# A two-layer graph attention kernel: the instruction orders of all five engines are changed

## The diff under test

The lists of calls of all five engines are put in another order, `RING_USERS` with them, and with some calls moved over the boundary of a turn (`exps(1, m2, 0, 0, 2)`, `high_o0T(m1, 0)` on ScalarE, `inverse_sums0(m1, 1)` on VectorE, `make_bias1(m2, 0)` on GpSimd). The calls and their work are the same. In TensorE's list the second graph's `attend(1, m4, 1)` and `attend(0, m1, 1)` come to stand behind `scores(1, m3, 1)`; the first graph's two stood one behind the other already. TensorE's and VectorE's parts in full, ScalarE's, GpSimd's and SyncE's cut:

```diff
 
 
 
-RING_USERS = ["pv0_0", "pv1_0", "g1_0", "ot_0", "v1_0", "wo_0", "v0_1", "xt0",
-              "xt1", "g1_1", "pv1_1", "v1_1", "ot_1", "g1_2", "pv0_1", "g0_0",
-              "g0_1", "g1_3", "wo_1", "g1_4", "g1_5", "g0_2", "x1t0", "g0_3",
-              "g0_4", "g0_5", "x1t1", "v0_0"]
+RING_USERS = ["g0_5", "pv0_0", "pv1_0", "g1_0", "ot_0", "wo_0", "g1_1", "v0_1",
+              "xt0", "g1_2", "xt1", "g1_3", "v1_0", "pv1_1", "pv0_1", "g0_0",
+              "g0_1", "g1_4", "g0_2", "wo_1", "g1_5", "v0_0", "ot_1", "g0_3",
+              "v1_1", "x1t0", "g0_4", "x1t1"]
 RING = 4
 assert len(RING_USERS) % RING == 0
 BANK = {name: i % RING for i, name in enumerate(RING_USERS)}
...
                 scores(0, n, 0, r)
                 project_qk(1, m2, 0, r)
                 transpose_out1(m4, 0, r)
+                project_out0(m1, 0, r)
+                project_qk(1, m2, 1, r)
+                project_v(0, n, 1, r)
+                transpose_x(p1, 0, r)
+                project_qk(1, m2, 2, r)
+                transpose_x(p1, 1, r)
+                project_qk(1, m2, 3, r)
                 project_v(1, m2, 0, r)
-                project_out0(m1, 0, r)
-                project_v(0, n, 1, r)
                 scores(1, m3, 1, r)
-                transpose_x(p1, 0, r)
-                transpose_x(p1, 1, r)
-                project_qk(1, m2, 1, r)
                 attend(1, m4, 1, r)
-                project_v(1, m2, 1, r)
-                transpose_out1(m4, 1, r)
-                project_qk(1, m2, 2, r)
                 attend(0, m1, 1, r)
-                scores(0, n, 1, r)
                 project_qk(0, p1, 0, r)
                 project_qk(0, p1, 1, r)
-                project_qk(1, m2, 3, r)
+                scores(0, n, 1, r)
+                project_qk(1, m2, 4, r)
+                project_qk(0, p1, 2, r)
                 project_out0(m1, 1, r)
-                project_qk(1, m2, 4, r)
                 project_qk(1, m2, 5, r)
-                project_qk(0, p1, 2, r)
+                project_v(0, p1, 0, r)
+                scores(1, m2, 0, r)
+                transpose_out1(m4, 1, r)
+                project_qk(0, p1, 3, r)
+                project_v(1, m2, 1, r)
                 transpose_x1(m1, 0, r)
-                project_qk(0, p1, 3, r)
-                scores(1, m2, 0, r)
                 project_qk(0, p1, 4, r)
+                transpose_x1(m1, 1, r)
                 project_qk(0, p1, 5, r)
-                transpose_x1(m1, 1, r)
-                project_v(0, p1, 0, r)
                 attend(0, n, 0, r)
                 attend(1, m3, 0, r)
 
...
                 n = Pair(r, off)
                 m4, m3, m2, m1, p1 = (n.plus(-4), n.plus(-3), n.plus(-2), n.plus(-1), n.plus(1))
 
-                inverse_sums0(m1, 1)
                 low_o0T(m1, 0)
                 negate(0, n, 0, (0, 1, 2, 3))
                 flip_probs(0, m1, 1)
                 add_residual0(m1, 0)
                 attention_out1(m4, 0)
-                values_out(1, m2, 0)
+                norm_input0(m1, 0)
                 values_out(0, n, 1)
+                low_xT(p1, 0)
+                norm_input1(m4, 0)
                 inverse_sums1(m3, 0)
-                flip_probs(1, m3, 0)
-                low_xT(p1, 0)
                 low_xT(p1, 1)
                 if is_peeled(r, off, -1):
                     low_weights(WO0)
+                flip_probs(1, m3, 0)
+                values_out(1, m2, 0)
                 negate(1, m3, 1, (0, 1, 2, 3))
-                attention_out1(m4, 1)
-                values_out(1, m2, 1)
-                norm_input0(m1, 0)
                 abs_max(n, 0)
                 inverse_sums0(n, 0)
                 low_o0T(m1, 1)
                 negate(0, n, 1, (0, 1, 2, 3))
                 flip_probs(0, n, 0)
-                norm_input1(m4, 0)
                 add_residual0(m1, 1)
+                flip_probs(1, m3, 1)
+                norm_input0(m1, 1)
+                values_out(0, p1, 0)
+                attention_out1(m4, 1)
+                negate(1, m2, 0, (0, 1, 2, 3))
                 inverse_sums1(m3, 1)
-                norm_input0(m1, 1)
-                flip_probs(1, m3, 1)
+                values_out(1, m2, 1)
+                norm_input1(m4, 1)
                 low_x1T(m1, 0)
-                negate(1, m2, 0, (0, 1, 2, 3))
                 low_x1T(m1, 1)
-                norm_input1(m4, 1)
-                values_out(0, p1, 0)
                 abs_max(n, 1)
+                inverse_sums0(n, 1)
 
             low_weights(WQ0, WK0, WV0)
 
...
                     load_adj0(p1)
                 spread_probs(0, m1, 1)
                 store(m5, 1)
+                load_adj1(m1)
                 spread_probs(1, m3, 0)
-                load_adj1(m1)
                 spread_probs(0, n, 0)
                 load_x(p2)
                 store(m4, 0)
...
             # ScalarE
-                high_o0T(m1, 0)
-                exps(1, m3, 0, 2, 4)
+                exps(1, m3, 0, 0, 2)
                 out1T_out(m4, 0)
-                exps(1, m3, 0, 4, 8)
+                exps(1, m3, 0, 2, 8)
-                exps(1, m3, 0, 8, 12)
+                exps(1, m3, 0, 8, 10)
+                exps(1, m3, 0, 10, 12)
+                high_o0T(m1, 1)
                 out1T_out(m4, 1)
-                high_o0T(m1, 1)
-                exps(1, m2, 0, 0, 2)
+                high_o0T(n, 0)
...
                 m4, m2, m1 = (n.plus(-4), n.plus(-2), n.plus(-1))
 
                 normalise0(m1, 1)
-                make_bias1(m2, 0)
+                residual1(m4, 0)
                 make_bias1(m2, 1)
-                residual1(m4, 0)
+                fold_scores0(n, 0)
+                inverse_std(1, m4, 0)
+                normalise0(n, 0)
                 residual0(n, r)
-                fold_scores0(n, 0)
                 inverse_std(0, m1, 0)
-                normalise0(n, 0)
+                make_bias1(m1, 0)
+                inverse_std(0, m1, 1)
                 residual1(m4, 1)
-                inverse_std(1, m4, 0)
-                inverse_std(0, m1, 1)
                 fold_scores0(n, 1)
                 inverse_std(1, m4, 1)
                 if is_peeled(r, off, 0):
...
```

More of the change, by code:

```diff
@@ L596, in body @@
                 m5, m4, m3, m2, m1, p1 = (n.plus(-5), n.plus(-4), n.plus(-3), n.plus(-2), n.plus(-1), n.plus(1))
-                high_o0T(m1, 0)
-                exps(1, m3, 0, 2, 4)
+                exps(1, m3, 0, 0, 2)
                 out1T_out(m4, 0)
-                exps(1, m3, 0, 4, 8)
+                exps(1, m3, 0, 2, 8)
                 qk_out(1, m2, 0, r)
-                exps(1, m3, 0, 8, 12)
-                norm_apply1(m5, 1)
-                exps(0, n, 0, 0, 6)
+                exps(1, m3, 0, 8, 10)
+                qk_out(1, m2, 1, r)
+                exps(1, m3, 0, 10, 12)
+                exps(0, n, 0, 0, 2)
                 high_xT(p1, 0)
+                qk_out(1, m2, 2, r)
                 high_xT(p1, 1)
@@ L609, in body @@
                     high_weights(WO0)
-                out1T_out(m4, 1)
[L611 to L615, removed]
-                high_o0T(m1, 1)
-                exps(1, m3, 1, 4, 6)
+                exps(0, n, 0, 2, 10)
+                norm_apply1(m5, 1)
+                qk_out(1, m2, 3, r)
+                exps(1, m3, 1, 0, 2)
+                exps(0, n, 0, 10, 12)
+                exps(1, m3, 1, 2, 4)
+                high_o0T(m1, 1)
+                out1T_out(m4, 1)
                 qk_out(0, p1, 0, r)
+                exps(1, m3, 1, 4, 8)
                 qk_out(0, p1, 1, r)
-                exps(1, m3, 1, 6, 12)
-                qk_out(1, m2, 3, r)
+                qk_out(1, m2, 4, r)
+                exps(1, m3, 1, 8, 12)
+                exps(0, n, 1, 0, 2)
+                qk_out(1, m2, 5, r)
                 norm_apply0(m1, 0)
-                qk_out(1, m2, 4, r)
-                exps(0, n, 1, 0, 4)
-                qk_out(1, m2, 5, r)
+                qk_out(0, p1, 2, r)
+                exps(0, n, 1, 2, 8)
+                norm_apply0(m1, 1)
+                qk_out(0, p1, 3, r)
+                exps(0, n, 1, 8, 10)
                 high_x1T(m1, 0)
[L627 to L630, removed]
+                exps(0, n, 1, 10, 12)
+                high_x1T(m1, 1)
                 norm_apply1(m4, 0)
                 qk_out(0, p1, 4, r)
-                high_x1T(m1, 1)
                 qk_out(0, p1, 5, r)
-                exps(1, m2, 0, 0, 2)
-                exps(0, n, 1, 8, 12)
+                high_o0T(n, 0)
                 if is_peeled(r, off, -1):
```

## The program it belongs to

```python
def layer0(x, adj):                       # bias = adj + adj
    q, k, v = x @ Wq.T, x @ Wk.T, x @ Wv.T + bv          # 12 heads of 32
    s = einsum('bqhd,bkhd->bhqk', q, k) * 384 ** -0.5 + 2 * adj
    p = nan_to_num(softmax(where(any(s != 0), s, -inf)))
    return einsum('bhqk,bkhd->bqhd', p, v) @ Wo.T + bo
def layer1(x, adj):
    q, k, v = x @ Wq + bq, x @ Wk + bk, x @ Wv + bv
    s = q k^T / sqrt(32) + beta * adj
    p = softmax(where(adj > 0, s, -9e15))
    return p v
x = layernorm(x + layer0(x, adj))
x = layernorm(x + layer1(x, adj))
```

## The kernel as it stood

| what | value |
|---|---|
| time, median of 3 (lowest, highest) | 2143.37 us (2141.89, 2144.39) |
| the profiled execution: its time, its span | 2141.5 us, 2139.7 us |
| granted TensorE clock, mean | 0.987 of full speed |
| PE busy | 2061.3 us, 96% |
| DVE busy | 1870.9 us, 87% |
| ACT busy | 1834.0 us, 86% |
| POOL busy | 1511.2 us, 71% |
| DMA share | 56.5% of 16 engines |
| chain that ended last | PE 86%, POOL 5%, issue 3%, DMA 3%, DVE 2% |

### One profiled run, no edit

The page is one execution under the profiler, slowest core; times in us unless marked ns, Lnnn a source line. Parts: engine busy times, 40 slices in busy tenths (PEclk is TensorE's granted clock), DMA queues, the critical chain, the costliest instruction groups (busy, mean ns, idle before and its releaser), DMA issues.

```text
span 2139.7 us, 86405 instructions
## 1 busy us (share of the span) xinstructions
PE 2061.3 (96%) x23808; PEld 1924.5 (90%) x23808; DVE 1870.9 (87%) x8452; ACT 1834.0 (86%) x7688; POOL 1511.2 (71%) x2059
## 2 busy tenths in 40 slices
PE   5799999999999999999999999999999999999984
PEld 4799999999999999999999999999999999999873
DVE  4588989999999999999999999999999899999875
ACT  4489888889889889889889889888988988988875
POOL 3667777777777777777777777777777777777663
PEclk9999999999999999999999999999999999999997
DMA  4255665665565565565565565556556556556454
GB/s 133 60 131 132 149 160 126 147 157 131 146 155 132 145 155 134 145 150 136 143 150 139 144 146 142 141 146 148 135 146 152 131 146 155 131 144 158 119 136 119
DMA packets 234654, 299.36 MB, mean 140 GB/s; under 512 B 26704, under 2 KB 226384, under 8 KB 234576
## 3 DMA queue, kind: packets, MB, share of 16 engines
q1 hardware_dynamic: 234576, 298.43, 56.5%
HBM read 46.67 MB, written 25.17 MB: 34 GB/s over the span
## 4 chain that ended last, share of the span: by engine, by line
PE 86%; POOL 5%; issue 3%; DMA 3%; DVE 2%; SPq 2%; ACT 0%; POOLq 0%; DVEq 0%
PE r_bank L365 22%; PE r_bank L366 20%; PE r_bank L367 20%; PE s_bank L416 10%; PE r_bank L432 8%; PE r_bank L348 2%; DMA prob0T<-flip 2%; PE r_bank L358 2%; PE r_bank L444 2%; POOL prob L914 2%; SPq L300 1%; POOL flip L896 1%; DVE flip L708 1%; DMA prob1T<-stage 0%; POOL norm L857 0%
## 5 line engine op out<-in xcount | busy, mean ns | idle before, releaser
L589 ACT ACTIVATE prob<-neg_s,heads 128x128 f32<-128x128 f32 x3072 | 1190.1, 393 | 49.5 <-DVE flip L708 42.5
L589 ACT ACTIVATION_READ_ACCUMULATOR prob<-neg_s,heads 128x1 f32 x3072 | 592.1, 193 | 0.0
L896 POOL TENSOR_TENSOR flip<-neg_s 128x768 f32<-128x768 f32 x128 | 235.7, 1842 | 265.3 <-DMA prob0T<-flip 255.1
L914 POOL TENSOR_TENSOR prob<-prob,heads 128x512 f32<-128x512 f32 x384 | 388.8, 1040 | 19.2 <-DVE heads L780 15.5
L365 PE MATMUL r_bank<-xT_hi,w_hi 128*128 128x256 f32 x1152 | 344.6, 299 | 16.6 <-DVE xT_lo L714 10.9
L692 DVE CUSTOM_DVE_ANT_0 neg_s<-s_bank,bias 128x128 f32<-128x128 f32 x1536 | 333.9, 286 | 15.4 <-PE s_bank L416 14.3
L365 PE MATMUL r_bank<-x1T_hi,w_hi 128*128 128x256 f32 x1152 | 342.3, 297 | 3.3 <-DVE x1T_lo L714 1.8
L692 DVE CUSTOM_DVE_ANT_0 neg_s<-s_bank,adj 128x128 f32<-128x128 f32 x1536 | 334.0, 286 | 1.7 <-PE s_bank L416 0.5
L366 PE MATMUL r_bank<-xT_lo,w_hi 128*128 128x256 f32 x1152 | 326.0, 283 | 0.0
L367 PE MATMUL r_bank<-xT_hi,w_lo 128*128 128x256 f32 x1152 | 325.9, 283 | 0.0
L367 PE MATMUL r_bank<-x1T_hi,w_lo 128*128 128x256 f32 x1152 | 323.9, 281 | 0.0
(11 more groups left out here) (83 smaller groups left out, 5443.9 us busy)
## 6 DMA issues: line engine op xcount, KB each, us to landing
prob0T<-flip SPq DMA_DIRECT2D x512, 192.0 KB, 3.6
prob1T<-stage SPq DMA_DIRECT2D x512, 192.0 KB, 3.6
x_in<-in_x_dram SPq DMA_DIRECT2D x128, 192.0 KB, 3.2
x_late<-x SPq DMA_DIRECT2D x64, 384.0 KB, 4.3
out_dram<-y SPq DMA_DIRECT2D x128, 192.0 KB, 2.7
adj<-in_adj_dram SPq DMA_DIRECT2D x256, 64.0 KB, 2.9
prob<-in_L_gnn_Wq_dram SPq DMA_DIRECT2D x1, 576.0 KB, 5.7
prob0T<-in_L_gnn_Wk_dram SPq DMA_DIRECT2D x1, 576.0 KB, 6.6
```

What stands on the lines that cost most here:

```text
L589: act.activation(prob[layer][:, h, :], neg_s[layer][:, h, :], ACT.Exp, bias=neg_max[layer][:, h:h + 1], scale=-1.0, accum_out=row_sum[laye ...
L896: pool.tensor_tensor(fold_a, neg_s[0][:, :, 0:N // 2], neg_s[0][:, :, N // 2:N], ALU.add).then_inc(fold_steps, 1)
L914: pool.tensor_tensor(prob[0][:, hs, :], prob[0][:, hs, :], inv_sum0[:, hs].unsqueeze(2).to_broadcast([P, HC, N]), ALU.mult).then_inc(probn ...
```

## Measured

Change in run time: -0.17%.

| what | before | after |
|---|---|---|
| time, median of 20 (lowest, highest) | 2143.36 us (2139.82, 2146.4) | 2139.11 us (2136.36, 2143.22) |
| the profiled execution: its time, its span | 2141.5 us, 2139.7 us | 2136.36 us, 2134.5 us |
| granted TensorE clock, mean | 0.987 | 0.987 |

The ratio of after to before is 0.9983, with a 95% interval of 0.9976 to 0.9990: 4.3 us faster by the medians. The profiled execution after is the fastest of its twenty, 2.75 us under their median, so the two spans differ by 5.2 us, a little more than the times.

What follows compares the result with a forecast made beforehand. TensorE was taken as the bound (busy 879.1 of 880 us). Per pair, 0.30 us saved less 0.09 and 0.08 us given back leaves 0.13 us, times 64 pairs 8 us: 2135 us, from 2123 to 2150 us in 8 of 10 cases.

Steps and rivals of the forecast that it cites:

- faster by over 0.2%: Outcome class for the whole kernel's time, after against before: more than 0.2% faster, given a chance of 0.64.
- within 0.2%: Outcome class for the whole kernel's time: after and before differ by no more than 0.2%, given a chance of 0.19.
- TensorE is the limit, so only what the order costs it counts: Whole kernel: TensorE busy 879.1 of 880 us, no matmul added or removed; time falls only by the order's cost to TensorE.
- The gain is the cost of separate attention groups: TensorE's list: an attention group standing alone costs 0.30 us together; the change leaves one small-tile stretch fewer per pair.
- 0.13 us per turn: Net gain on TensorE per pair: 0.30 us saved, less 0.09 and 0.08 us given back; times 64 pairs 8 us.
- The saving of one stretch: TensorE, per pair: one stretch of small-tile work fewer, 0.30 us saved.
- The switch from scores to attention: TensorE, per pair: given back 0.09 us, if it costs what the other direction does (0.77 against 0.68 us).
- The extra place where a projection follows transposes: TensorE, per pair: one more separate transpose gives back 0.08 us, as in a first matmul's 0.37 against 0.28 us.
- Fill and drain at zero, give or take 3 us: Start and end of the kernel: reordering them was put at zero, give or take 3 us.
- The strongest way to the other side: Softmax chain late for one attention group each turn: a 0.3 us wait per pair, loss of 11 us, 2154 us.

## Looking back

### Why the prediction was right in its range, and which steps of it failed

The prediction said 2135 us, within 2123 to 2150, and gave 0.64 to "faster by over 0.2%". Measured were 2139.11 us and a ratio of 0.9983 (0.9976 to 0.9990). That is faster and inside the range, but by 0.17%, which falls into the class "within 0.2%" that had only 0.19. The forecast gain was 8 us, the measured one 4.3 us. Two terms were mis-sized, in opposite directions, and that the time came within 4 us of the forecast is in part luck: the gain of the steady turns was put too low by more than half, and the loss at the two ends was left out.

A turn is one round of the loop. Turn 12, which starts near 402 us before, is past the filling of the pipeline; turn 63 is the first without a next pair to project, and with it the pipeline drains.

**TensorE is the limit, so only what the order costs it counts: right.** In both traces TensorE is busy for all of 1000 to 2000 us at the full granted clock, over the whole kernel with the same 23,808 matmuls, and the turn went from 31.90 to 31.61 us. VectorE and ScalarE, at 91% and 90% of that stretch after, kept up in the steady state.

**The gain is the cost of separate attention groups: right.** With one projection put between the second graph's two attention groups again, the turn goes back to 31.88 us and the kernel to 2152.67 us, 13.6 us more, while TensorE is never seen idle in the steady turns. A lone group holds it for 0.79 us against 0.68 with another behind it, and the matmul behind the stretch takes 0.39 in place of 0.28 us.

**0.13 us per turn: too small, it is 0.29 us.** The saving of one stretch was put at 0.30 us and measures 0.34. The terms given back were wrong. The switch from scores to attention was priced at 0.09 us, like the one in the other direction, and adds nothing (0.88 us from scores to the next start, with attention, a projection or transposes behind, and the attention group behind takes its full 0.68). The extra place where a projection follows transposes costs 0.08 to 0.09 us, and was forecast at 0.08, but it was matched by 0.08 us saved because three transposes stand behind scores where six stood before, which the forecast left out. Small waits take 0.04. Over 50 steady turns the gain is 14.7 us.

**Fill and drain at zero, give or take 3 us: the step that failed most.** The start of turn 12 came 5.2 us later and the stretch from turn 62 to the end took 4.3 us longer, 9.5 us together, in the profiled executions. With the orders of before in turns 63 and later alone the kernel took 2131.88 us, 7.2 us less than after; with those of before in the first five turns as well 2130.70 us. So the new order of the last turns is what slows the drain. The waits say how, in part: the new lists are built around a next pair whose projections fill TensorE ahead of the layer 1 scores. Without it TensorE waits 4.3 us for a copy of keys that ScalarE does behind exponentials, which themselves wait 3.6 us for VectorE's transpose. With the old order in the last turns the waits for such copies fall from 6.3 to 1.1 us, but others change too, and TensorE's idle time from turn 63 on falls from 43.1 to 36.1 us in all.

**The strongest way to the other side, a wait for one attention group in every turn at 2154 us: did not happen.** The softmax chain was late now and then, not in every turn: TensorE waited 0.2 us for it at 227.66 us and 1.4 us at 324.85 us, and not again until turn 62.

The main cause of the measured outcome: the steady turns became 0.29 us shorter (14.7 us in all), because TensorE switches less between kinds of matmul groups, and about two thirds of that were given back at the two ends. On half of the graphs the same change made the kernel 6.6 us slower (1127.91 against 1121.30 us), as a fixed loss beside a gain per turn does.

What stays open: the order of the first five turns moves the start of turn 12 by 5 us in every trace (402.4, 402.6 and 402.7 us in the order of before, 407.5, 408.1 and 408.3 in the new one), but putting it back lowered the median by 1 to 2 us only. In the trace with only those turns put back, what is lost again lies in turn 62 (37.1 us, at a lower granted clock, against 33.9 in the one trace after). That trace is of the fastest of twenty executions, so whether the usual one has the long turn as well is not known. The same holds for the drain: the old order is worth 6.1 us there from turn 63 on (106.6 against 112.7 us), turn 62 takes 3.0 us of it back in that pair of traces, and the medians are 7.2 us apart. Which calls of the five lists cost the drain its time was not tested one by one.

### What to carry to other kernels

When one engine is busy all of the time, sum what a change of group kind costs in the starts of its instructions, in both directions and for each neighbour; small terms repeat in every turn. Then price fill and drain apart from the steady turn: a list tuned for the steady state has calls in it that vanish when there is no next pair, and the turns without them may need another list (here that was worth 7.2 us of 2139). Running both kernels on half of the data tells a fixed loss from a gain per turn.

### What the runs showed of the hardware

Switching between kinds of groups on TensorE is not symmetric here. An attention group (32-column tiles) holds TensorE for 0.68 us when another follows and for 0.76 to 0.80 us when scores or a projection follow. A score group (32-row tiles) holds it for 0.88 us whether attention, a projection or transposes follow, and attention behind it runs at its full 0.68 us, where a projection behind it takes 0.22 us to the next start in place of 0.12. No trace has two score groups in a row, so how much of the 0.88 us is a cost of leaving is not shown. The Trainium skill, in "TensorEngine Tiling (Array Packing)", section Key Properties, says that changing the tiling mode drains TensorE. The trace agrees for attention followed by scores (0.77 us for the group before the switch, against 0.68); for scores followed by attention it shows no cost beyond the 0.88 us that a score group takes in any case.

In turn 62 TensorE idles 2.1 to 2.7 us in all, and in three traces (the first five turns put back, the last turns put back, both) the granted clock falls behind it. With the first five turns put back, these are two stretches of that turn:

```profile
2000.00:2005.00 5.00, 3.11 (x33) 2.54 (x34) 3.79 (x28) 3.55 (x18) 2.42 (x4) 0.97 0.60 150
2005.00:2010.00 5.00, 5.00 (x28) 5.00 (x27) 3.90 (x17) 3.52 (x17) 4.48 (x7) 0.69 0.11 13
```

The mean of 0.69 is a part at 1.2 GHz and the rest at 2.4: TensorE is busy all five microseconds and gets through 28 matmuls, against 53 in the five after. That turn took 37.1 us here and 33.9 us in the profiled execution after, where the clock stayed at 1.00 in it; TensorE was busy for 34.4 us of it in place of 31.9. In the three traces the longest single wait ahead of the fall was 1.6 us, in the two without a fall (the kernel after, and the one with the attention groups taken apart) 1.1 and 1.2 us. But in the kernel before TensorE waited 2.2 us at once in this turn, and the clock stayed at 1.00, so the length of one wait does not decide it alone. Over the twenty executions after, the four with the lowest mean granted clock (0.983) took 2139.7 to 2143.2 us, the three with the highest (0.987) 2136.4 to 2139.4 us.
